# Expert stage: x transposed two groups ahead, scores and gate chain a block up, the next gates' broadcasts ahead of the output's store

## The chip, the core and the metric

The kernel runs on one core of a Trainium2 chip. The metric is the device time of one execution in microseconds (us); three runs of the kernel before took 799.59, 799.62 and 802.47 us, so the median is 799.62 us. The engines are PE (TensorE), DVE (VectorE), ACT (ScalarE), POOL (GpSimd) and SP (SyncE), which here only issues DMAs.

## The reference

64 sequences of 128 tokens with 128 channels go through a gated cross attention and then a gated mixture of experts. The change touches the second half only:

```python
x = x + tanh(g_ffn[0]) * ffn(layernorm(x), expert_sel, keys, values)
def ffn(x, expert_sel, keys, values):              # 32 experts of 64, the best 4 per token
    xt = x.reshape(-1, D)                          # 8192 tokens, D = 128
    gates = sigmoid(einsum('nd,ed->ne', xt, expert_sel))
    sel_val, sel_idx = top_k(gates, 4)
    gate_full = zeros_like(gates).at[rows, sel_idx].set(sel_val)
    scores = relu(einsum('nd,edf->nef', xt, keys)) * gate_full[:, :, None]
    return einsum('nef,efv->nv', scores, values)
```

All experts are computed for all tokens; a gate of zero takes out the experts that were not chosen.

## The kernel before, in words

The attention stage takes the first half of the time. The expert stage works on 16 groups of 512 tokens (4 sequences). A group has 16 blocks `f`; a block is two experts, 128 hidden units. For each block PE runs `up` (three f16 matmuls of 512 columns: high and low halves of x and keys, lines 516 to 518) into one of four PSUM banks, VectorE's `hidden` takes the relu and multiplies by the gates (line 970), ScalarE's `high` rounds the product to f16 (684), GpSimd subtracts to get the low half (1132), and PE's `down` (532 to 534) adds three more matmuls into the group's output. `down` trails `up` by four blocks (LAG), over the group's edge too.

Each engine has its own order, written out by hand in a function `body(i, f...)`, and between the blocks of group i the work for other groups is placed:

- For group i+1: PE turns x (`turn_x`, four f32 transposes, 478) into the PSUM bank `bank_xy`; ScalarE copies its f16 high half (`copy_x`, 666), VectorE subtracts for the low half (`low_x`, 912); PE computes the expert scores (`select`, twelve small matmuls, 491 to 493); ScalarE takes their exponential (`gate_exp`, 672); VectorE works through the sigmoid and the choice of four (`gates` to `gates_kept`, 922 to 961), spread over six blocks; PE transposes the gates (`turn_g`, 499), ScalarE copies them out (`copy_g`, 678).
- For group i-1: ScalarE scales the output (`copy_y`, 689), PE turns it (`turn_y`, 542, in the same bank as x), VectorE adds it to x (`residual`, 976).
- For group i+2: ScalarE normalizes x (`normed`, 659).

`hidden` needs each gate on 64 partitions. So SyncE's `spread` stores the group's gates to DRAM (315, 64 KB), waits until that has landed, and reads them back with a broadcast (324): eight chunks of two blocks, each two DMAs of 256 KB, 4 MB a group. A chunk is issued once `hidden` of the group before has used its place in `gates_wide`. `store` (329) writes a group's output, 256 KB. All these DMAs are issued by SyncE in one order, on one queue. Before the change, the order in its loop is `store` of group i-2, then `spread` of group i:

```python
            with sp.Fori(0, GROUPS // 2 - 1) as k:
                store(k * 2, 0)
                spread(k * 2 + 2, 0)
                store(k * 2 + 1, 1)
                spread(k * 2 + 3, 1)
```

Of the kernel before, what the change touches and what calls it, by code (L numbers as in the profile page):

```python
# [41 lines left out]
BLOCKS = EXPERTS * FE // P  # L42
TILES = 4
GROUPS = B // TILES
# [25 lines left out]
def build(nc, x, ctx_in, fside, mask, g_xattn, g_ffn, wq, bq, wk, bk, wv, bv, wo, bo,  # L70
          expert_sel, keys, values, ident_c, headmask_c, remmask_c, restart_c, fsideT, wv_strips, bv_strips,
          maskeye_c, maskeye_rem_c, out, gates_dram):
    with ExitStack() as stack:
# [174 lines left out]
        @block.sync  # L248
        def _(sp):
            sp.dma_start(x_all[:, 0:X_CUTS[1], :], x[:, 0:X_CUTS[1], :]).then_inc(x_in[0], 16)  # L250
            for dst, src in ((ident, ident_c), (wq_sb, wq), (wk_sb, wk), (wv_sb, wv), (wo_sb, wo),
                             (remmask, remmask_c), (headmask, headmask_c), (wv_st, wv_strips),
                             (maskeye, maskeye_c), (maskeye_rem, maskeye_rem_c)):
                sp.dma_start(dst[:], src).then_inc(weights_in, 16)
            column = lambda v: v.rearrange("(d a) -> d a", a=1)
            everywhere = lambda v, m: v.rearrange("(a d) -> a d", a=1).broadcast_to([P, m])
            sp.dma_start(bias_q[:], column(bq)).then_inc(small_in, 16)
            sp.dma_start(bias_k[:], column(bk)).then_inc(small_in, 16)
            sp.dma_start(bv_rows[:], everywhere(bv, D)).then_inc(small_in, 16)
            for e in range(2):  # L260
                sp.dma_start(bv_st[KMAIN * e:KMAIN * e + KMAIN, :],
                             bv_strips[e:e + 1, :].broadcast_to([KMAIN, HALF * STRIP])).then_inc(small_in, 16)
            sp.dma_start(bo_rows[:], everywhere(bo, D)).then_inc(small_in, 16)
            sp.dma_start(gates_in[:, 0:1], everywhere(g_xattn, 1)).then_inc(small_in, 16)
            sp.dma_start(gates_in[:, 1:2], everywhere(g_ffn, 1)).then_inc(small_in, 16)
            def load_ctx(u, slot):

                sp.dma_start(ctxT[:, slot, :], ctx_in[bass.ds(u, 1)].rearrange("o d k -> (o d) k")).then_inc(ctx_ld[slot], 16)

            def load_mask(u, p):  # L270

                sp.dma_start(mask_in[:, p, :], mask[bass.ds(u, 1)].rearrange("o k s -> (o k) s")).then_inc(mask_ld[p], 16)

            def load_g(u, p):

                sp.dma_start(prob_g[:, p, :], fside[bass.ds(u, 1)].rearrange("o s k -> (o s) k")).then_inc(g_ld[p], 16)

            def load_gT(u, p):

                sp.dma_start(probT[:, p, :], fsideT[bass.ds(u, 1)].rearrange("o k s -> (o k) s")).then_inc(gT_ld[p], 16)  # L280

            def reload(k, p, slot, with_ctx=True):

                sp.wait_ge(mask16_ready, k + 1)
                load_mask(k + 2, p)
                sp.wait_ge(w_ready, k + 1)
                load_g(k + 2, p)
                if with_ctx:
                    sp.wait_ge(v_done, k + 1)
                    load_ctx(k + RING4, slot)  # L290
                sp.wait_ge(d_copied, k + 1)
                load_gT(k + 2, p)

            load_ctx(0, 0)
            load_mask(0, 0)
            for u in range(1, RING4):
                load_ctx(u, u)
                if u == 1:
                    load_mask(1, 1)
                    load_g(0, 0)  # L300
                    load_gT(0, 0)
            load_g(1, 1)
            load_gT(1, 1)
            with sp.Fori(0, B // UNROLL - 1) as i:
                for j in range(UNROLL):
                    reload(i * UNROLL + j, j % 2, j)
            for k in range(B - UNROLL, B - 2):
                reload(k, k % 2, k % RING4, with_ctx=False)

            outr = out.rearrange("(g j) s d -> s g j d", j=TILES)  # L310

            def spread(i, p):

                sp.wait_ge(gates_copied, i + 1)
                sp.dma_start(gates_dram[p].rearrange("e j n -> j e n"),
                             gates_all[:]).then_inc(gates_stored, 16)
                sp.wait_ge(gates_stored, (i + 1) * 16)
                by_half = gates_dram[p].rearrange("(h f) j n -> h (f j n)", h=2)
                for c in range(BLOCKS // CUT):
                    cut = slice(c * CUT, (c + 1) * CUT)  # L320
                    after(sp, hid_ready, (i - 1) * BLOCKS + (c + 1) * CUT)
                    for h in range(2):
                        src = by_half[h:h + 1, c * CUT * GT:(c + 1) * CUT * GT].broadcast_to([FE, CUT * GT])
                        sp.dma_start(gates_wide[h * FE:(h + 1) * FE, cut, :].rearrange("p f n -> p (f n)"),
                                     src).then_inc(wide_in[c], 16)

            def store(i, p):
                sp.wait_ge(y_ready, i + 1)
                sp.dma_start(outr[:, bass.ds(i, 1)].rearrange("s g j d -> s (g j) d"), y_out[:, p]).then_inc(stored[p], 16)

            spread(0, 0)
            spread(1, 1)
            with sp.Fori(0, GROUPS // 2 - 1) as k:
                store(k * 2, 0)
                spread(k * 2 + 2, 0)
                store(k * 2 + 1, 1)
                spread(k * 2 + 3, 1)
            store(GROUPS - 2, 0)
            store(GROUPS - 1, 1)
            for p in range(2):  # L340
                sp.wait_ge(stored[p], 16 * (GROUPS // 2))
# [3 lines left out]
        def _(pe):  # L345
# [199 lines left out]
            def body(i, p):  # L545
                for f in range(BLOCKS):
                    up(i, f, p)
                    if f >= LAG:
                        down(i, f - LAG, p)
                    elif group(i - 1):  # L550
                        down(i - 1, BLOCKS + f - LAG, 1 - p)
                    if f == 6 and group(i - 1):
                        turn_y(i - 1)
                    if group(i + 1):
                        if f == 0:
                            turn_x(i + 1)
                        if f == 2:
                            select(i + 1, 1 - p)
                        if f == 10:
                            turn_g(i + 1)  # L560

            def extra(t):

# [11 lines left out]
                    turn_g(0)  # L575

            steps(pe, step, extra)
            bodies(pe, body)
            for f in range(BLOCKS - LAG, BLOCKS):
                down(GROUPS - 1, f, 1)  # L580
            turn_y(GROUPS - 1)
# [3 lines left out]
        def _(act):  # L585
# [76 lines left out]

            def copy_x(i, p):
                act.wait_ge(xt_done, i + 1)
                after(act, u_done, (i - 1) * BLOCKS + 1)
                act.copy(x2_hi[:, p, :], ps[:, bank_xy, :]).then_inc(xhi_ready, 1)

            def gate_exp(i):
# [21 lines left out]

            def body(i, p):
                for f in range(BLOCKS):
                    high(i, f)
                    if f == 4 and group(i - 1):
                        copy_y(i - 1, 1 - p)
                    if isinstance(i, int) and i == 0 and f == 4:
                        root(3, FIRST, B)
                    if group(i + 1):
                        if f == 0:
                            copy_x(i + 1, 1 - p)  # L700
                        if f == 2:
                            gate_exp(i + 1)
                        if f == 10:
                            copy_g(i + 1)
                    if group(i + 2):
                        if f == 13:
                            if isinstance(i, int) and i == 0:
                                act.wait_ge(offset_ready, 2)
                            normed(i + 2)
# [47 lines left out]
        def _(dve):  # L757
# [150 lines left out]

            def low_x(i, p):
                dve.wait_ge(xhi_ready, i + 1)  # L910
                after(dve, u_done, (i - 1) * BLOCKS + 1)
                dve.tensor_tensor(x2_lo[:, p, :], ps[:, bank_xy, :], x2_hi[:, p, :], ALU.subtract).then_inc(xlo_ready, 1)

            def chain(i, k):
# [64 lines left out]
            def body(i, p, uses):  # L979
                for f in range(BLOCKS):  # L980
# [7 lines left out]
                        rstd(3, rstd2, FIRST, B)  # L988
                        offsets(offset2, mean2, rstd2, FIRST, B, offset_ready)
                    if group(i + 1):  # L990
                        if f == 1:
                            low_x(i + 1, 1 - p)
                        if f == 3:
                            gates(i + 1)
                        if f == 4:
                            gates_top(i + 1)
                        if f == 5:
                            gates_against(i + 1)
                        if f == 6:
                            gates_more(i + 1)  # L1000
                        if f == 7:
                            gates_rank(i + 1)
                        if f == 8:
                            gates_kept(i + 1)

            def extra(t):
# [208 lines left out]
```

## Time and profile before

| | before |
|---|---|
| median of three runs | 799.62 us |
| the profiled execution | 800.97 us, span 799.1 us |
| PE busy | 725.5 us, 91% of the span |
| VectorE, ScalarE, GpSimd busy | 613.2, 550.4, 570.0 us |
| from the first hid of group 2 to that of group 15 | 302.21 us |

The span runs from the first instruction to the last of the profiled execution; the execution's own time has 1.87 us more around it. A busy share is an average over the attention and the expert stage, which have different limits; the expert stage begins at about 411 us. Matmuls are pipelined: a row gives one matmul 0.38 us, though the next starts 0.22 us later.

### The profile page before, as it was taken

What the parts mean: (1) busy time and instruction counts of PE and PEld (TensorE: products, weight loads), DVE (VectorE), ACT (ScalarE), POOL (GpSimd) and SP (SyncE); (2) the same over time, 40 slices, a digit from 0 to 9 for tenths busy, and PEclk for the clock granted to TensorE, in tenths of its full rate; (3) what the DMA queues carried; (4) which work ended last, traced back from release to release, by engine and by line L of the source; (5) the groups of instructions that cost most, each with busy time, mean ns of one, the idle gap of its engine ahead of it and who ended that gap; (6) DMA issues with size and microseconds to landing.
All of it is one profiled execution on the core that took longest, in us unless ns stands there. A gap on an engine that the chain in (4) does not pass through costs nothing.

```text
span 799.1 us, 22641 instructions
## 1 busy us (share of the span) xinstructions
PE 725.5 (91%) x6008; PEld 441.2 (55%) x6008; DVE 613.2 (77%) x1554; ACT 550.4 (69%) x1939; POOL 570.0 (71%) x805
## 2 busy tenths in 40 slices
PE   5849999999799999999857999999999999999997
PEld 4626777777567777777533444444444444444443
DVE  2668999999999999999838666667666666766654
ACT  2557999999799999999814655555555555555543
POOL 0327878878578778878606877788777778777786
PEclk8858999999899999999968999999999999999999
DMA  5532222222122222222026877787988777798774
GB/s 147 201 108 57 67 65 58 67 66 62 43 55 68 66 62 59 68 66 65 23 60 156 209 179 191 183 195 185 217 206 193 189 181 186 186 216 207 189 188 115
DMA packets 71556, 102.02 MB, mean 128 GB/s; under 512 B 18016, under 2 KB 54240, under 8 KB 71008
## 3 DMA queue, kind: packets, MB, share of 16 engines
q1 hardware_dynamic: 70512, 95.74, 49.5%
q10 hardware_dynamic: 1008, 5.85, 2.1%
q8 instruction: 17, 0.28, 0.2%
q14 instruction: 19, 0.16, 0.1%
HBM read 96.31 MB, written 5.24 MB: 127 GB/s over the span
## 4 chain that ended last, share of the span: by engine, by line
PE 42%; DVE 22%; DMA 10%; ACT 10%; issue 10%; SPq 2%; DVEq 1%; POOL 1%; ACTq 0%; POOLq 0%
DMA gates_wide<-gates_dram 6%; ACT soft L610 4%; PE ps L518 4%; PE ps L516 4%; PE ps L517 4%; DMA gates_dram<-gates_all 4%; PE ps L532 4%; PE ps L533 4%; PE ps L534 4%; DVE negmax L838 3%; PE ps L438 3%; DVE sums L822 3%; PE ps L367 2%; DVE hid L970 2%; DVE negmax L843 2%
## 5 line engine op out<-in xcount | busy, mean ns | idle before, releaser
L1132 POOL TENSOR_TENSOR hid_lo<-hid,hid_hi 128x512 f16<-128x512 f32 x256 | 293.0, 1158 | 96.6 <-ACT hid_hi L684 78.1
L684 ACT CAST hid_hi<-hid 128x512 f16<-128x512 f32 x256 | 156.5, 616 | 181.7 <-DVE hid L970 179.3
L970 DVE SCALAR_TENSOR_TENSOR hid<-ps,gates_wide 128x512 f32<-128x512 f32 x256 | 174.7, 689 | 118.9 <-PE ps L518 70.0
L610 ACT ACTIVATE soft<-ps,negmax 128x77 f32<-128x77 f32 x512 | 158.2, 336 | 8.3 <-DVE negmax L838 6.6
L1084 POOL TENSOR_TENSOR wmain<-soft,prob_g 128x512 f32<-128x512 f32 x64 | 76.1, 1189 | 78.1 <-ACT soft L610 67.5
L610 ACT ACTIVATION_READ_ACCUMULATOR soft<-ps,negmax 128x1 f32 x512 | 111.1, 217 | 0.0
L532 PE MATMUL ps<-hid_hi,values_hi 128*128 128x512 f16 x256 | 97.0, 379 | 1.4 <-POOL hid_lo L1132 1.4
L516 PE MATMUL ps<-x_hi,keys_hi 128*128 128x512 f16 x256 | 98.2, 383 | 0.1
L517 PE MATMUL ps<-x_lo,keys_hi 128*128 128x512 f16 x256 | 98.3, 384 | 0.0
L518 PE MATMUL ps<-x_hi,keys_lo 128*128 128x512 f16 x256 | 98.2, 384 | 0.0
L533 PE MATMUL ps<-hid_hi,values_lo 128*128 128x512 f16 x256 | 97.0, 379 | 0.0
L534 PE MATMUL ps<-hid_lo,values_hi 128*128 128x512 f16 x256 | 97.0, 379 | 0.0
L1103 POOL TENSOR_TENSOR kblk<-kT,headmask 128x308 f32<-128x308 f32 x64 | 45.1, 705 | 33.3 <-ACT kT L628 25.5
L838 DVE TENSOR_REDUCE negmax<-ps 128x4 f32<-128x308 f32 x128 | 55.0, 471 | 8.6 <-PE ps L377 7.2
L857 DVE TENSOR_TENSOR soft<-ps,negmax 128x308 f32<-128x308 f32 x128 | 54.7, 469 | 0.0
L843 DVE TENSOR_REDUCE negmax<-ps 128x4 f32<-128x308 f32 x128 | 54.7, 469 | 0.0
L367 PE MATMUL ps<-kblk,qT 32*128 32x308 f32 x512 | 52.0, 476 | 2.0 <-ACT soft L610 2.0
L822 DVE TENSOR_REDUCE sums<-soft 128x8 f32<-128x616 f32 x64 | 50.4, 787 | 2.4 <-ACT soft L653 0.4
L1091 POOL TENSOR_TENSOR wrem<-soft,prob_g 128x104 f32<-128x104 f32 x128 | 47.8, 395 | 0.0
L653 ACT ACTIVATE soft<-soft 128x616 f32<-128x616 f32 x64 | 46.5, 727 | 0.0
L408 PE MATMUL ps<-ident,soft 128*128 128x128 f32 x256 | 39.4, 277 | 6.0 <-ACT qT L631 6.0
L850 DVE TENSOR_TENSOR wT<-ps,probT 128x512 f32<-128x512 f32 x64 | 43.6, 681 | 0.1
(132 smaller groups left out, 1533.5 us busy)
## 6 DMA issues: line engine op xcount, KB each, us to landing
gates_wide<-gates_dram SPq DMA_DIRECT2D x256, 256.0 KB, 7.4
mask_in<-in_mask_BxSxS_ik SPq DMA_DIRECT2D x64, 128.0 KB, 2.1
ctxT<-in_ctx SPq DMA_DIRECT2D x64, 102.5 KB, 2.0
probT<-in_fsideT SPq DMA_DIRECT2D x64, 64.0 KB, 1.9
out<-keys_raw SPq DMA_DIRECT2D x16, 256.0 KB, 2.3
x_all<-in_x ACTq DMA_DIRECT2D x2, 1536.0 KB, 6.2
prob_g<-in_fside_BxSxS SPq DMA_DIRECT2D x64, 38.5 KB, 1.8
keys_raw<-in_L_ffn_keys ACTq DMA_DIRECT2D x1, 1024.0 KB, 5.2
```

Source lines behind the costliest of these rows:

```text
L516: pe.matmul(o, keys_hi[:, w], x2_hi[:, p, :], start=True, stop=False)
L517: pe.matmul(o, keys_hi[:, w], x2_lo[:, p, :], start=False, stop=False)
L518: pe.matmul(o, keys_lo[:, w], x2_hi[:, p, :], start=False, stop=True).then_inc(u_done, 1)
L532: pe.matmul(o, values_hi[:, w], hid_hi[:, s, :], start=(f == 0), stop=False)
L533: pe.matmul(o, values_lo[:, w], hid_hi[:, s, :], start=False, stop=False)
L534: pe.matmul(o, values_hi[:, w], hid_lo[:, s, :], start=False, stop=(f == BLOCKS - 1)).then_inc(down_done, 1)
L610: v = act.activation(soft[:, p, h * KEYS:(h + 1) * KEYS], ps[:, bank_lg[r], (h - 4 * r) * KEYS:(h - 4 * r + 1) * KEYS], ACT.Exp, bias=negm ...
L684: act.copy(hid_hi[:, f % RING, :], hid[:, f % LAG, :]).then_inc(hhi_ready, 1)
L838: dve.tensor_reduce(negmax[:, p, 4 * r:4 * r + 4], heads_of(ps[:, bank_lg[r], 0:4 * KEYS]), AX.X, ALU.max, negate=True).then_inc(max_ready ...
L970: dve.scalar_tensor_tensor(hid[:, f % LAG, :], ps[:, bank_u[f % UP], :], 0.0, gates_wide[:, f, :], ALU.max, ALU.mult).then_inc(hid_ready, 1)
L1084: pool.tensor_tensor(wmain[:].rearrange("p c (e k) -> p c e k", e=2), pairs(0)[:, :, KREM:KREM + P].rearrange("p c (e k) -> p c e k", e=2) ...
L1132: pool.tensor_tensor(hid_lo[:, f % RING, :], hid[:, f % LAG, :], hid_hi[:, f % RING, :], ALU.subtract).then_inc(hlo_ready, 1)
```

## The change

SyncE no longer waits for an output before it spreads the next gates: the output of group i-2 is stored inside `spread(i)`, after the fifth of the eight chunks. PE turns x of group i+2 at the end of group i's blocks, where it turned x of group i+1 in block 0 (group 1's x is still turned in block 0 of group 0). `copy_x` comes ahead of block 0's `high`, `low_x` after block 0's `hidden`. `select`, `gate_exp`, the six parts of the chain, `turn_g` and `copy_g` all come one block earlier, `normed` two blocks earlier. PE's loop covers groups 3 to 12 and not 3 to 14; the others are written out.

```diff
@@ -309,7 +309,7 @@
 
             outr = out.rearrange("(g j) s d -> s g j d", j=TILES)
 
-            def spread(i, p):
+            def spread(i, p, and_store=False):
 
                 sp.wait_ge(gates_copied, i + 1)
                 sp.dma_start(gates_dram[p].rearrange("e j n -> j e n"),
@@ -323,6 +323,8 @@
                         src = by_half[h:h + 1, c * CUT * GT:(c + 1) * CUT * GT].broadcast_to([FE, CUT * GT])
                         sp.dma_start(gates_wide[h * FE:(h + 1) * FE, cut, :].rearrange("p f n -> p (f n)"),
                                      src).then_inc(wide_in[c], 16)
+                    if and_store and (c + 1) * CUT == 10:
+                        store(i - 2, p)
 
             def store(i, p):
                 sp.wait_ge(y_ready, i + 1)
@@ -331,10 +333,8 @@
             spread(0, 0)
             spread(1, 1)
             with sp.Fori(0, GROUPS // 2 - 1) as k:
-                store(k * 2, 0)
-                spread(k * 2 + 2, 0)
-                store(k * 2 + 1, 1)
-                spread(k * 2 + 3, 1)
+                spread(k * 2 + 2, 0, and_store=True)
+                spread(k * 2 + 3, 1, and_store=True)
             store(GROUPS - 2, 0)
             store(GROUPS - 1, 1)
             for p in range(2):
@@ -551,13 +551,15 @@
                         down(i - 1, BLOCKS + f - LAG, 1 - p)
                     if f == 6 and group(i - 1):
                         turn_y(i - 1)
+                    if isinstance(i, int) and i == 0 and f == 0:
+                        turn_x(1)
                     if group(i + 1):
-                        if f == 0:
-                            turn_x(i + 1)
-                        if f == 2:
+                        if f == 1:
                             select(i + 1, 1 - p)
-                        if f == 10:
+                        if f == 9:
                             turn_g(i + 1)
+                    if group(i + 2) and f == BLOCKS - 1:
+                        turn_x(i + 2)
 
             def extra(t):
 
@@ -575,7 +577,13 @@
                     turn_g(0)
 
             steps(pe, step, extra)
-            bodies(pe, body)
+            for i in range(3):
+                body(i, i % 2)
+            with pe.Fori(1, GROUPS // 2 - 2) as k:
+                body(k * 2 + 1, 1)
+                body(k * 2 + 2, 0)
+            for i in range(GROUPS - 3, GROUPS):
+                body(i, i % 2)
             for f in range(BLOCKS - LAG, BLOCKS):
                 down(GROUPS - 1, f, 1)
             turn_y(GROUPS - 1)
@@ -662,7 +670,7 @@
 
             def copy_x(i, p):
                 act.wait_ge(xt_done, i + 1)
-                after(act, u_done, (i - 1) * BLOCKS + 1)
+                after(act, u_done, (i - 1) * BLOCKS)
                 act.copy(x2_hi[:, p, :], ps[:, bank_xy, :]).then_inc(xhi_ready, 1)
 
             def gate_exp(i):
@@ -690,20 +698,20 @@
 
             def body(i, p):
                 for f in range(BLOCKS):
+                    if f == 0 and group(i + 1):
+                        copy_x(i + 1, 1 - p)
                     high(i, f)
                     if f == 4 and group(i - 1):
                         copy_y(i - 1, 1 - p)
                     if isinstance(i, int) and i == 0 and f == 4:
                         root(3, FIRST, B)
                     if group(i + 1):
-                        if f == 0:
-                            copy_x(i + 1, 1 - p)
-                        if f == 2:
+                        if f == 1:
                             gate_exp(i + 1)
-                        if f == 10:
+                        if f == 9:
                             copy_g(i + 1)
                     if group(i + 2):
-                        if f == 13:
+                        if f == 11:
                             if isinstance(i, int) and i == 0:
                                 act.wait_ge(offset_ready, 2)
                             normed(i + 2)
@@ -908,7 +916,7 @@
 
             def low_x(i, p):
                 dve.wait_ge(xhi_ready, i + 1)
-                after(dve, u_done, (i - 1) * BLOCKS + 1)
+                after(dve, u_done, (i - 1) * BLOCKS)
                 dve.tensor_tensor(x2_lo[:, p, :], ps[:, bank_xy, :], x2_hi[:, p, :], ALU.subtract).then_inc(xlo_ready, 1)
 
             def chain(i, k):
@@ -988,19 +996,19 @@
                         rstd(3, rstd2, FIRST, B)
                         offsets(offset2, mean2, rstd2, FIRST, B, offset_ready)
                     if group(i + 1):
-                        if f == 1:
+                        if f == 0:
                             low_x(i + 1, 1 - p)
+                        if f == 2:
+                            gates(i + 1)
                         if f == 3:
-                            gates(i + 1)
+                            gates_top(i + 1)
                         if f == 4:
-                            gates_top(i + 1)
+                            gates_against(i + 1)
                         if f == 5:
-                            gates_against(i + 1)
+                            gates_more(i + 1)
                         if f == 6:
-                            gates_more(i + 1)
+                            gates_rank(i + 1)
                         if f == 7:
-                            gates_rank(i + 1)
-                        if f == 8:
                             gates_kept(i + 1)
 
             def extra(t):
```

## Rows read from the trace of the kernel before

**Rows 1.** The page's busy us, share of the span and instructions by engine.

```profile
PE 725.5 (91%) x6008; PEld 441.2 (55%) x6008; DVE 613.2 (77%) x1554; ACT 550.4 (69%) x1939; POOL 570.0 (71%) x805
```

**Rows 2.** Busy time by stage: us, each engine (instructions), PEclk, DMA share, GB/s.

```profile
445.67:470.05 24.38, 23.19 (x123) 10.99 (x121) 15.63 (x33) 13.82 (x25) 18.57 (x17) 1.00 0.80 190
470.05:772.26 302.21, 287.46 (x1518) 138.41 (x1516) 201.99 (x416) 161.40 (x308) 238.29 (x208) 1.00 0.82 195
```

**Rows 3.** PE's waits, 470.05 to 772.26: total us, times, longest.

```profile
PE ps L491 <- ACT x_hi L666: 8.2, 7, 1.5
PE ps L491 <- DVE x_lo L912: 6.6, 6, 1.3
```

**Rows 4.** PE in order of time, 664 to 692: start, us, line, tile.

```profile
664.24 0.60 PE L542 MATMUL ps<-ident,keys_raw 128*128 128x128 f32 x4
...
669.85 0.27 PE L499 MATMUL ps<-ident,gsel 128*128 128x128 f32 x1
...
676.44 0.38 PE L516 MATMUL ps<-x_hi,keys_hi 128*128 128x512 f16 x1
...
680.54 0.38 PE L534 MATMUL ps<-hid_lo,values_hi 128*128 128x512 f16 x1
682.20 0.19 PE L491 MATMUL ps<-sel_hi,x_hi 128*128 128x32 f16 x1 [1.28 <-DVE x_lo L912]
...
687.69 0.60 PE L542 MATMUL ps<-ident,keys_raw 128*128 128x128 f32 x4
```

**Rows 5.** The chain of waits, 664 to 712: start, us, what.

```profile
671.38 2.78 DMA gates_dram<-gates_all
...
674.79 4.43 DMA gates_wide<-gates_dram
...
680.69 0.56 ACT x_hi L666
681.27 0.70 DVE x_lo L912
...
687.85 0.44 PE ps L542 x4
```

**Rows 6.** ScalarE in order of time, 664 to 692.

```profile
670.66 0.27 ACT L678 ACTIVATE gates_all<-ps 128x128 f32<-128x128 f32 x1
```

**Rows 7.** SyncE's DMA issues in order of time, 664 to 692.

```profile
670.87 0.40 SPq L329 DMA_DIRECT2D out<-keys_raw  x1
```

**Rows 8.** The chain of waits over the span, three landings of the gates' store.

```profile
411.30 2.51 DMA gates_dram<-gates_all
...
438.44 2.56 DMA gates_dram<-gates_all
...
508.37 3.32 DMA gates_dram<-gates_all
```

**Rows 9.** DMA share (and GB/s) in 0.25 us slices, 666:676 and 686:696.

```profile
DMA  9997999999999888410000069982222000000025
GB/s 246 262 246 164 229 229 262 229 229 262 262 229 229 197 213 180 82 33 0 0 0 0 0 186 293 285 275 43 70 88 68 4 0 0 0 0 0 0 82 246
...
DMA  9999999999999999999999999798641100000899
```

**Rows 10.** Output stores: landing min/median/max; DMA from 784 us, slices of 0.38 us.

```profile
DMA to landing us min/median/max: 2.3/2.3/3.7
...
DMA  9999999997200000000000000000000000088400
...
out<-keys_raw SPq DMA_DIRECT2D x2, 256.0 KB, 3.0
```

**Rows 11.** PE and VectorE at the first groups, in order of time.

```profile
423.45 0.18 PE L491 MATMUL ps<-sel_hi,x_hi 128*128 128x32 f16 x1 [7.80 <-issue]
...
425.25 0.69 DVE L970 SCALAR_TENSOR_TENSOR hid<-ps,gates_wide 128x512 f32<-128x512 f32 x1 [1.31 <-PE ps L518]
```

**Rows 12.** ScalarE in order of time, in group 1.

```profile
449.49 1.28 ACT L672 ACT_TABLE_LOAD   x1
```

## The prediction

> **What bounds the kernel now.** I read the page's busy shares first: PE is busy 91% of the span, far above every other engine [rows 1], so time can only come out of PE's gaps or out of PE's own work. The change touches the expert stage alone, so next the table by stage: from the first hid of group 2 to that of group 15 there are 13 groups in 302.21 us, 23.25 us each, at a granted clock of 1.00; the group before them took 24.38 us [rows 2]. Then PE's waits inside those 13 groups: only two rows, both at the scores' first matmul (L491), 8.2 us and 6.6 us, 13 waits in all [rows 3]. So PE stops once a group, at `select`.
>
> PE's order in one group gives its own floor. From one turn of y to the next is 687.69 - 664.24 = 23.45 us. The last matmul before `select` starts at 680.54, a running PE starts the next one 0.22 later, and `select` starts at 682.20: a hole of 1.44 us [rows 4]. Without it the group would take 22.0 us. That is the floor as long as PE issues the same instructions.
>
> Why the hole: the chain of waits runs in a circle. The store of the gates to DRAM lands 2.78 us after its issue at 671.38, the first broadcast 4.43 us after 674.79, at 679.22; then hid 0 and hid 1, the copy of x_hi (0.56), x_lo (0.70), and only then `select` [rows 5]. PE finished the up block that hid 0 reads at about 676.44 + 0.65 = 677.1 [rows 4], so the gates are some 2.1 us late. PE does not stop for that itself (`down` trails by four blocks); it stops because x_lo stands behind hid 0 and hid 1 in VectorE's order. From `select` PE needs eight blocks to the turn of the gates, and the circle closes. It is a latency loop of 23.3 us around a PE that needs 22.0.
>
> **The change, part by part.**
>
> *Gate chain a block up.* Scores move from block 2 to 1, VectorE's chain and the turn of the gates (10 to 9) with them. The distance from `select` to the turn stays eight blocks, but from the turn to the next group's first up block there are now six blocks, not five. A block is (676.44 - 669.85 - 0.11) / 5 = 1.30 us [rows 4]; the 0.11 is the turn of the gates, by its distance to the next matmul.
>
> *x two groups ahead.* The four transposes cost PE 0.44 us as the turn of y does [rows 5], once a group before and after: no gain on PE. What goes is the copy of x_hi between hid 0 and x_lo, and hid 1: from the landing at 679.22 to `select` at 682.20 are now 2.98 us; they become 0.1 to wake VectorE, 0.69 for one hid [rows 11], 0.70 for x_lo and the 0.23 between x_lo's end (681.97) and `select`: 1.7 us [rows 4, 5]. The copy is hidden behind the first up block of the new group, where ScalarE would wait for hid 0. If that cover went, it would cost back 0.56 a group.
>
> *SyncE's order.* The output's store is issued at 670.87 for 0.40 us and the gates' store only at 671.38, though their copy ended at 670.66 + 0.27 = 670.93 [rows 5 to 7]. Without it I take 671.05: 0.3 earlier. The gates' landing becomes that of the two stores that had no output store ahead, 2.51 and 2.56 us, instead of 2.78 [rows 8]. With the 3.32 seen once the slack below is gone for that group.
>
> *The sum for a group*, counted from the start of the turn of the gates: copy done 1.08, issue 1.2, landed 3.75, first broadcast issued 4.4 (674.79 is 0.63 after the landing at 674.16), landed 8.8 us. PE: 0.11 + 6 x 1.30 + 0.44 + 0.65 = 9.0, the end of the up block that hid 0 reads. `select` comes two `down` and one `up` later, at 10.9, and wants the gates landed by 10.9 - 1.7 = 9.2. They land 0.4 us before they would stall PE. So the hole closes and PE's 22.0 us takes over as the bound.
>
> *The DMA queue, late next.* All of it is one queue. A group's broadcasts start to flow about 4.2 us after the gates' store is issued (675.6 by the slices) and run at full share until some 693.25, the last engine until 694.0: 17.7 to 18.4 us. The output's store is 1.0 us of bytes (four slices near 290 GB/s) [rows 9]; now it stands between the fifth and sixth chunk. So the stream ends 4.0 + 18.7 = 22.7 to 4.0 + 19.4 = 23.4 us after the gates' store. At a period of 22.0 the next gates' store is issued before that. It needs about 0.9 us to reach the engines (670.87 to the first bytes at 671.75 [rows 7, 9]), that is 22.9, so it is held by 0 to 0.5 us, against a slack of 0.4. The trace does not show an output store inside the stream, nor a gates' store behind it. For the first the bounds are 0 and 3.7 us, the landing of the one output store issued while broadcasts still ran (the first of the last two, whose median is 3.0), against 2.3 for the median of all [rows 10]; I take the 1.0 us of bytes, since that stream kept its full share until 787 [rows 10]. For the second: 0, and 3.7 - 2.3 = 1.4 us; I take 0.1 a group, because most of the wait falls under the launch.
>
> The Trainium skill, "DMA: Bandwidth & Descriptors", section "Queues, rings and completion order", says that each DMA engine consumes a queue's descriptors in ring order. By that rule alone the gates' store waits for every byte issued before it, and the group would be the 22.9 us of the first rival; the 3.7 us store agrees with the rule, the 0.9 us launch says how much of it is hidden.
>
> The sixth to eighth chunks land 1.0 us later behind the store. They arrive every 17.7 / 8 = 2.2 us where PE uses one every 2 x 1.30 = 2.6, so by the sixth there are 2 us to spare. The store in turn waits for a residual that VectorE does at block 10, before that point is reached.
>
> *Costs taken as nothing.* `normed` at block 11 instead of 13: ScalarE is busy 161.4 of 302.21 us [rows 2]; bounds 0 and 0.1 a group. PE's loop has one turn fewer and two more bodies written out: the same instructions; bounds -0.3 and +1 us in all. The transposes at a group's end wait for x2 of block 11 and a residual of block 10, both over 2 us old by then.
>
> *The first groups.* At the start PE stands 7.80 us before the first `select`, because x_lo comes after a variance on VectorE; now it directly follows hid 0 and `select` comes at about 420.2 instead of 423.45, 3.2 us earlier. But the variance still stands before hid 2, and of VectorE's time only the 1.31 us wait for PE is free [rows 11]. Bounds 0 and 3.2; I take 1.5, near the free wait. Group 1 loses its hole too but keeps a table load of 1.28 us on ScalarE in its gate chain [rows 12]: of 24.38 - 22.0 = 2.4 us I take half, 1.2; bounds 0 and 2.4.
>
> *Total.* 13 x (23.25 - 22.1) = 14.95, + 1.5 + 1.2 = 17.6 us. The profiled execution took 800.97 us (span 799.1 and 1.87 around it), so it would be 783.4; the median of the runs is 1.35 below it, 799.62, and the same difference gives **782.0 us**.
>
> **Rivals.** (1) The DMA queue becomes the bound: nothing of the gates' store overlaps the stream before it, and a group is 4.0 + 17.9 + 1.0 = 22.9 us. For it: the stream is at full share already, 82% of the stage [rows 2]. Against: the 0.9 us launch overlaps anyway. Gain 13 x 0.35 + 2.7 = 7.3: 792.3 us. (2) The change doesn't do what it says: the gates arrive no earlier against PE (a landing near 3.3 each group [rows 8], and copy or issue later by as much), `select` at block 1 sees the same lateness with one block less to absorb it, and only the start gains: about 797.5 us. Against: the landing in the steady groups is 2.78 [rows 5], and nothing in the copy or the issue is slower than before. (3) Slower: the output's store holds the broadcasts for its 3.7 us landing instead of 1.0 of bytes. The queue's loop is then 4.0 + 17.9 + 3.7 - 0.9 = 24.7 us, against 23.25 now; it decides from 2.3 us of holding. Cost 13 x 1.45 - 2.7 = 16: 815.8 us. For it: one row. Against: that same stream showed no gap [rows 10].
>
> **How the numbers follow.** Forecast 0.75, rival 1 0.13, rival 2 0.06, rival 3 0.06. A measurement of this kernel tells about 0.5% (4 us) from no change; so faster holds the forecast and rival 1, less a little of rival 1's upper end, 0.87; same 0.07; slower 0.06. The forecast's own range is 777 (no stall left: 13 x 1.25 + 3.2 + 2.4 = 21.9, to 777.7) to 789 (0.6 of stall a group). The stated range takes in rival 1: 776 to 793.
>
> **What would show it.** Right: PE's waits at L491 nearly gone; from turn of y to turn of y 22.0 to 22.2 us; hid 0 within 0.4 us of its up block; the gates' store issued some 1.2 us after the turn. Rival 1: L491 still waits for x_lo 0.5 to 1 us, gates' store landing over 3 us, DMA share near 1 with no empty slices. Rival 3: gaps in the broadcast stream at the store and hid waiting at blocks 10 to 14. The prediction is wrong if the period stays above 22.5 us, or if another wait of PE (turns of x or y, `down`) takes the hole's place.

## The result, and the profile after

The changed kernel takes 779.15 us in the median of four runs (777.51 to 781.72), the kernel before 799.85 us, also of four: a ratio of 0.974, 95% interval 0.970 to 0.977. Forecast were 782.0 us and the range 776 to 793. The profiled execution took 777.51 us (span 775.6).

The table by stage, from the first hid of group 1, of group 2 and of the last group, the columns as in [rows 2]:

```profile
439.51:461.58 22.07, 21.86 (x116) 10.44 (x115) 15.51 (x32) 13.82 (x25) 17.84 (x17) 1.00 0.89 202
461.58:747.19 285.61, 285.61 (x1518) 139.16 (x1517) 200.71 (x416) 162.39 (x308) 238.01 (x209) 1.00 0.87 206
```

The 13 groups take 285.61 us, 22.0 each (the last one 21.4), against 302.21 [rows 2], and PE is busy for all of it. The list of PE's waits in that stretch has no row at all, where before it had the 13 waits at the scores [rows 3]. The chain of waits of the same stretch holds PE alone:

```profile
by line: PE ps L532 15.8%; PE ps L516 15.8%; PE ps L533 15.7%; PE ps L518 15.7%; PE ps L534 15.7%; PE ps L517 15.7%; PE ps L542 2.0%; PE ps L478 1.8%; PE ps L499 0.5%; PE ps L492 0.5%; PE ps L493 0.5%; PE ps L491 0.4%
```

One group on PE, in order of time, against [rows 4]:

```profile
606.44 0.27 PE L499 MATMUL ps<-ident,gsel 128*128 128x128 f32 x1
...
614.32 0.60 PE L478 MATMUL ps<-ident,x 128*128 128x128 f32 x4
614.76 0.38 PE L516 MATMUL ps<-x_hi,keys_hi 128*128 128x512 f16 x1
...
617.13 0.38 PE L534 MATMUL ps<-hid_lo,values_hi 128*128 128x512 f16 x1
617.35 0.18 PE L491 MATMUL ps<-sel_hi,x_hi 128*128 128x32 f16 x1
```

The scores start 0.22 us after the last matmul ahead of them (617.35 after 617.13); in [rows 4] that was 1.66. The same group on SyncE, against [rows 7], and on VectorE:

```profile
607.54 0.57 SPq L315 DMA_DIRECT2D gates_dram<-gates_all  x1
610.12 6.34 SPq L324 DMA_DIRECT2D gates_wide<-gates_dram  x10
616.67 0.44 SPq L331 DMA_DIRECT2D out<-keys_raw  x1
617.22 3.90 SPq L324 DMA_DIRECT2D gates_wide<-gates_dram  x6
```

```profile
615.79 0.69 DVE L978 SCALAR_TENSOR_TENSOR hid<-ps,gates_wide 128x512 f32<-128x512 f32 x1 [1.22 <-POOL hid_lo L1140]
616.40 0.68 DVE L920 TENSOR_TENSOR x_lo<-ps,x_hi 128x512 f16<-128x512 f32 x1
```

The gates' store is issued 1.10 us after the turn of the gates, the first broadcast 2.58 us after that. Its second half, issued at 610.70, took 4.3 us, so the gates were there at 615.0, 8.6 us after the turn; hid 0 started at 615.79. The spare time in this group is about 0.75 us; over the 13 groups of this trace and of two more of the same kernel it is 0.35 to 1.12, as the second half takes 4.0 to 4.8 us to land. (The row blames GpSimd, whose block in question was done two microseconds earlier; hid 0 starts 0.2 us later after its up block than its neighbours do, which stays unexplained.)

The first two traces differ by 23.5 us, the medians by 20.7. Part of the former lies ahead of anything edited: the first hid came at 414.08 and not 418.60. The first run below shows that this is chance.

### The profile page after: what moved, and what is told of

It is laid out like the page before. It is cut to its first block, busy times and chain, and to the rows that moved or that the text cites. A ratio compares the mean times of both kernels' runs of the same rounds, so it can differ in the third digit from the quotient of the medians.

```text
span 775.6 us, 22583 instructions
## 1 busy us (share of the span) xinstructions
PE 717.9 (93%) x6008; PEld 438.2 (56%) x6008; DVE 611.4 (79%) x1554; ACT 552.6 (71%) x1939; POOL 570.6 (74%) x805
## 4 chain that ended last, share of the span: by engine, by line
PE 58%; DVE 19%; ACT 9%; issue 7%; DMA 3%; SPq 1%; DVEq 1%; POOL 0%; ACTq 0%; POOLq 0%
PE ps L532 7%; PE ps L516 7%; PE ps L534 7%; PE ps L518 7%; PE ps L533 7%; PE ps L517 7%; ACT soft L618 5%; DVE negmax L846 3%; PE ps L438 3%; DVE sums L830 3%; PE ps L367 2%; DVE negmax L851 2%; PE ps L397 2%; PE ps L449 2%; PE ps L416 2%
```

## Experiments

The period in what follows is the distance between the first and the 14th turn of y, over 13: 23.31 us before (454.48 to 757.47), 22.01 after.

**The two kernels again.** No edit.

> The changed kernel once more, to see what of its gain lies ahead of the expert stage. In the first pair of traces the changed kernel's first hid came 4.5 us earlier (414.08 against 418.60), of which 1.8 us stood at the third sequence, 1.1 more by the 32nd and 1.6 between the last softmax and the first hid, though nothing there was edited. Theory 'chance': these 4.5 us vary from execution to execution, the stage period is 22.0 us again, the first hid falls anywhere from 413 to 419, the time is 777 to 782 us. Rival 'effect of the edit': the first hid falls at 414 again within 0.5 us.

> The kernel before once more, one look. Theory 'chance' of the changed kernel's repeat: the last softmax and the first hid fall at other times than 395.0 and 418.6 by up to a few us; the stage period is 23.25 again. Rival 'effect of the edit': 395.0 and 418.6 again within 0.5 us.

The first hid of the changed kernel, then of the kernel before, in these executions:

```profile
415.78 0.69 DVE L978 SCALAR_TENSOR_TENSOR hid<-ps,gates_wide 128x512 f32<-128x512 f32 x1 [7.82 <-DMA gates_wide<-gates_dram]
```

```profile
414.36 1.29 DVE L970 SCALAR_TENSOR_TENSOR hid<-ps,gates_wide 128x512 f32<-128x512 f32 x2 [7.69 <-DMA gates_wide<-gates_dram]
```

So the kernel before can be as early as the changed one was; chance. The spans 778.7 and 797.8 are 19.1 us apart, the times 778.2 (the median of four; ratio 0.975, 0.972 to 0.977) and 799.7 (one run). Period 22.01 again, and 23.50 for the kernel before, where 23.25 was expected: its period is not quite constant either.

**SyncE's old order in the changed kernel.**

```diff
-                spread(k * 2 + 2, 0, and_store=True)
-                spread(k * 2 + 3, 1, and_store=True)
+                store(k * 2, 0)
+                spread(k * 2 + 2, 0)
+                store(k * 2 + 1, 1)
+                spread(k * 2 + 3, 1)
```

> The changed kernel with SyncE's old order (output's store, then the gates). Theory 'loop': what matters is the length of the loop gates' landing -> x_lo -> scores -> eight blocks -> turn of the gates -> landing, against PE's 22.0 us. In the changed kernel the first chunk lands at about 615.0 and hid 0 starts at 615.79, so the loop is some 0.75 us shorter than PE's 22.0; the old order adds 0.43 us to the issue and 0.3 to the landing, 0.75 together: the loop is 22.0, the period 22.0 to 22.1 and the time 779 to 781 us. Rival 'the new order is needed' (hid 0 already waits for the gates, no slack): period 22.75, 13 to 14 groups at 0.75, about 789 us. The prediction's own slack of 0.4 us would give 22.3 and 784 us.

Measured: 796.15 us, ratio 0.997 (0.995 to 1.000), period 23.35. Nearly the whole gain is gone, which neither theory had. SyncE, VectorE's residual and hid 0, and PE's scores in one group, whose turn of the gates starts at 593.62:

```profile
596.05 0.40 SPq L331 DMA_DIRECT2D out<-keys_raw  x1
596.57 0.58 SPq L315 DMA_DIRECT2D gates_dram<-gates_all  x1
599.44 8.79 SPq L324 DMA_DIRECT2D gates_wide<-gates_dram  x14
```

```profile
595.19 0.68 DVE L986 TENSOR_TENSOR keys_raw<-ps,x_all 128x512 f32<-128x512 f32 x1
...
604.31 0.69 DVE L980 SCALAR_TENSOR_TENSOR hid<-ps,gates_wide 128x512 f32<-128x512 f32 x1 [2.56 <-DMA gates_wide<-gates_dram]
```

```profile
605.70 0.18 PE L493 MATMUL ps<-sel_hi,x_hi 128*128 128x32 f16 x1 [1.01 <-issue]
```

The gates' store now comes 2.95 us after the turn, not 1.10: the output's store ahead of it waits for the residual of block 10, which ends at 595.87, while the turn stands in block 9. In the kernel before, residual and turn stood in the same block, and that wait cost next to nothing.

**The same, with the residual two blocks earlier.** It separates that wait from the bytes of the output ahead of the gates.

```diff
-                    if f == 10 and group(i - 1):
+                    if f == 8 and group(i - 1):
                         residual(i - 1, 1 - p, uses)
```

> The run with SyncE's old order in the changed kernel, with one more edit: VectorE's residual of the group before stands in block 8 instead of 10. Theory 'the wait inside the store': in that run SyncE issued the gates' store 2.94 us after the turn of the gates, because the output's store ahead of it waits for the residual of block 10, which starts 1.57 us after a turn that now stands in block 9; with the residual in block 8 the output's store is issued before the gates are copied, the gates' store again 1.1 us after the turn, period 22.0 to 22.1, 778 to 781 us. Rival 'the bytes ahead of it' (256 KB of output in the queue in front of the gates hold their landing by about 1 us): gates' store issued at 1.1, but hid 0 still late, period 22.4 or more, 784 us or more.

Measured: 779.27 us, ratio 0.975 (0.973 to 0.977), period 22.01. The wait it was; 256 KB of output ahead of the gates cost nothing when they are issued 1.4 us earlier:

```profile
610.29 0.39 SPq L331 DMA_DIRECT2D out<-keys_raw  x1
611.67 0.58 SPq L315 DMA_DIRECT2D gates_dram<-gates_all  x1
```

**The gate chain in its old blocks.** Each of `select`, `gate_exp`, the six parts of the chain, `turn_g` and `copy_g` one block later:

```diff
-                        if f == 1:
+                        if f == 2:
                             select(i + 1, 1 - p)
-                        if f == 9:
+                        if f == 10:
                             turn_g(i + 1)
...
```

> The changed kernel with scores, gate chain and the turn of the gates in their old blocks (2, 3 to 8, 10); x two groups ahead and SyncE's new order stay. Theory 'loop': the scores and the turn keep their distance of eight blocks, so the loop has the same length and only its phase against PE moves; hid 0 starts about 0.55 us later than its up block allows, PE does not stop, period 22.0, time 779 to 780 us. Rival 'one block of lead' (the prediction's wording: the gates have six blocks instead of five to come back): 1.3 us less lead, 0.75 of it covered, period 22.5 us and 786 us; without any slack 23.3 and 797 us.

Measured: 782.52 us, ratio 0.981 (0.976 to 0.986), period 22.18, most groups 22.0 and some up to 22.8. The loop theory holds at the scores (PE never waits there), and misses what comes next. One of the long groups, VectorE, then ScalarE, then PE:

```profile
597.43 0.69 DVE L978 SCALAR_TENSOR_TENSOR hid<-ps,gates_wide 128x512 f32<-128x512 f32 x1 [1.81 <-DMA gates_wide<-gates_dram]
...
600.58 1.29 DVE L978 SCALAR_TENSOR_TENSOR hid<-ps,gates_wide 128x512 f32<-128x512 f32 x2 [1.25 <-DMA gates_wide<-gates_dram]
...
603.78 0.69 DVE L978 SCALAR_TENSOR_TENSOR hid<-ps,gates_wide 128x512 f32<-128x512 f32 x1 [0.22 <-DVE ps L932]
```

```profile
604.58 0.62 ACT L692 CAST hid_hi<-hid 128x512 f16<-128x512 f32 x1 [1.82 <-DVE hid L978]
605.11 0.68 ACT L697 ACTIVATE keys_raw<-ps,y_scale 128x512 f32<-128x512 f32 x1
```

```profile
605.84 0.66 PE L542 MATMUL ps<-ident,keys_raw 128*128 128x128 f32 x4 [0.50 <-ACT keys_raw L697]
```

Late gates push hid 0 to 4 back; ScalarE's copy of y stands behind the high half of block 4, and PE's turn of y in block 6 waits for that copy. The block of lead is what keeps this second path off PE.

**x one group ahead** (scores a block up and SyncE's new order stay).

```diff
-                    if isinstance(i, int) and i == 0 and f == 0:
-                        turn_x(1)
                     if group(i + 1):
+                        if f == 0:
+                            turn_x(i + 1)
...
-                    if group(i + 2) and f == BLOCKS - 1:
-                        turn_x(i + 2)
...
+                    high(i, f)
                     if f == 0 and group(i + 1):
                         copy_x(i + 1, 1 - p)
-                    high(i, f)
```

> The changed kernel with x turned one group ahead again: transposes in block 0, the copy of x_hi behind block 0's high, x_lo in block 0; chain a block up and SyncE's new order stay. Theory 'loop': hid 0 -> high -> copy of x_hi -> x_lo -> scores stands in the loop again, 2.95 us for 1.65: loop 21.25 + 1.3 = 22.55 us, PE stops about 0.5 us a group before the scores, time 786 us. Rival 'one block of lead': the block shift carries the gain, period 22.0 to 22.1, time 779 to 781 us.

Measured: 792.33 us, ratio 0.992 (0.989 to 0.996), period 22.77. PE's waits between 480 and 720 us:

```profile
PE ps L491 <- DVE x_lo L918: 3.6, 5, 0.8
PE ps L491 <- issue: 3.4, 6, 0.6
```

The hole at the scores is back, 0.6 us in 11 groups. It is the theory's side, but the period is longer than its 22.55 us and the reason is another: the gates are not late here. In the steady groups hid 0 starts 0.60 us after the last matmul of its up block has started, as in the changed kernel (once 0.65), with the gates there 0.1 us or more before. The path from hid 0 over `high` and the copy of x_hi to x_lo is simply longer than the two blocks that PE has before the scores in block 1:

```profile
602.53 0.69 DVE L918 TENSOR_TENSOR x_lo<-ps,x_hi 128x512 f16<-128x512 f32 x1 [1.24 <-ACT x_hi L672]
```

**SyncE's order alone, in the kernel before** (the first diff of this section the other way round, with the output's store inside `spread`).

> The kernel before with SyncE's new order alone. Theory 'loop': the loop loses 0.43 us at the issue and 0.3 at the landing, period 23.25 - 0.75 = 22.5 us, PE still stops about 0.6 us a group before the scores, time 799.8 - 13.5 x 0.75 = 789.7 us. Rival 'only the issue' (the landing does not get shorter, as the store now shares the queue with the broadcasts): period 22.85, 794 us. Rival 'the store in the stream holds the chunks': period 23.25 or more, 800 us or more.

Measured: 787.37 us, ratio 0.983 (0.980 to 0.986), period 22.58: the issue 1.10 us after the turn instead of 1.53, and the broadcast 2.56 us after that instead of 2.89, are both kept. The loop theory holds (22.5 us and 789.7 said). What is left of the hole between 480 and 720 us:

```profile
PE ps L491 <- DVE x_lo L912: 3.0, 6, 0.7
PE ps L491 <- issue: 1.4, 4, 0.5
PE ps L491 <- ACT x_hi L666: 0.8, 1, 0.8
```

**x two groups ahead alone** (the changed kernel with the edits of the old SyncE order and of the old chain blocks together).

> The kernel before with x turned two groups ahead alone (transposes at the end of the group, copy of x_hi ahead of block 0's high, x_lo in block 0, normed in block 11); gate chain in its old blocks, SyncE's old order. Theory 'loop': the loop loses 1.3 us: 23.25 - 1.3 = 21.95, just PE's own 22.0; period 22.0 to 22.1, 779 to 781 us, so that this one part gives nearly all of the gain. Rival 'every part is needed': the gain is shared out, period 22.5 or more, 786 us or more.

Measured: 790.33 us, ratio 0.989 (0.985 to 0.993), period 22.59. The rival held. PE's waits between 480 and 720 us:

```profile
PE ps L544 <- ACT keys_raw L699: 3.8, 9, 0.9
PE ps L493 <- DVE x_lo L922: 0.2, 1, 0.2
```

The scores no longer wait; the turn of y does, by the path of the run with the chain in its old blocks, with gates that come later still.

**The output written twice.** A second copy to a spare tensor behind each output store inside `spread`: 256 KB more in the queue a group.

> The changed kernel; each output stored inside the broadcasts is written a second time to a spare tensor right behind (256 KB more in the queue a group, about 1.0 us of bytes). Theory 'the queue is the next bound': from one gates' store's bytes to the next are 2.35 us of hand-over, 19.1 us of stream: 21.45 us against PE's 22.0; with 1.0 more 22.45 us, so period 22.4 to 22.5 and about 785 us. Rival 'there is room' (the DMA engines are idle 13% of the stage, 2.9 us a group): period 22.0, 779 us. The rival of the prediction in which a store costs its landing (2.3 us and more): period 23.8 or more, 804 us.

Measured: 780.71 us, ratio 0.975 (0.972 to 0.978), period 22.07. There is room, but little: 11 of the 13 periods are 22.0, the first is 22.48 and the eighth 22.33. Towards the eighth the first broadcast follows the gates' store later from group to group, 2.59, 2.58, 2.73, 2.77, 2.88, 2.96 and then 3.41 us, where it is 2.55 to 2.58 in the steady groups of the changed kernel; there hid 0 is late:

```profile
612.11 0.58 SPq L316 DMA_DIRECT2D gates_dram<-gates_all  x1
615.52 6.23 SPq L325 DMA_DIRECT2D gates_wide<-gates_dram  x10
```

```profile
620.71 0.69 DVE L980 SCALAR_TENSOR_TENSOR hid<-ps,gates_wide 128x512 f32<-128x512 f32 x1 [1.58 <-DMA gates_wide<-gates_dram]
```

So with 1.0 us more of bytes the gates' store begins to be held behind the stream, and a queue with twice the output needs about as long for a group as PE. The Trainium skill ("DMA: Bandwidth & Descriptors", section "Queues, rings and completion order") says that descriptors are consumed in ring order on each DMA engine; the 3.41 us agree with it. In the changed kernel the 2.55 to 2.58 us show no such hold.

**A faster version: the last statistics in the first wait.** The 40 sequences' variance, root and offsets move from blocks 1 to 5 of group 0 ahead of its first hid, where VectorE and ScalarE wait for the first gates.

```diff
+                    if isinstance(i, int) and i == 0 and f == 0:
+                        root(3, FIRST, B)
                     high(i, f)
...
-                    if isinstance(i, int) and i == 0 and f == 4:
-                        root(3, FIRST, B)
...
+                if isinstance(i, int) and i == 0:
+                    dve.wait_ge(bn2_ready, B)
+                    variance(3, bn2, mean2, FIRST, B)
+                    rstd(3, rstd2, FIRST, B)
+                    offsets(offset2, mean2, rstd2, FIRST, B, offset_ready)
                 for f in range(BLOCKS):
                     hidden(i, f)
...
```

> The changed kernel with the last layernorm statistics (variance, root, rstd, offsets of 40 sequences) moved from blocks 1 and 5 of group 0 ahead of its first hid, where VectorE and ScalarE wait 7.5 and 5.4 us for the first gates. Theory 'the first group is bound by VectorE': variance 2.8 us, the wait for the root 1.2 and rstd 2.4 leave VectorE's path there; PE's waits for hid_lo (0.32, 0.30) and for the gates' selection (2.69) in group 0 go: first to second group 25.4 -> 22.3 us, the time 3 us below the changed kernel's: about 776 us. Rival 'it does not fit': the statistics take 7 us and more (a table load of 1.3 us and the waits between small instructions), so hid 0 starts as much later as the group gets shorter: no change within 0.5 us.

> The changed kernel on the same chip as the version with the early statistics, for the comparison of the two: 779 us, period 22.0.

Measured: 774.54 us, ratio to the kernel before 0.969 (0.966 to 0.972), beside 778.22 us and 0.974 (0.972 to 0.976) for the changed kernel on the same chip: 3.7 us less, and the fastest kernel here. PE's waits in the first group, of the changed kernel (its first trace) and of this one:

```profile
PE ps L491 <- issue: 5.5, 1, 5.5
PE ps L499 <- DVE gsel L969: 2.7, 1, 2.7
PE ps L532 <- POOL hid_lo L1140: 0.6, 2, 0.3
```

```profile
PE ps L491 <- issue: 6.0, 1, 6.0
```

The statistics fit: the last of them is done at 415.8, the gates come at 417.8.

```profile
415.61 0.20 DVE L814 SCALAR_TENSOR_TENSOR offset<-mean,rstd 128x40 f32<-128x40 f32 x1
417.87 0.69 DVE L978 SCALAR_TENSOR_TENSOR hid<-ps,gates_wide 128x512 f32<-128x512 f32 x1 [2.06 <-DMA gates_wide<-gates_dram]
```

The wait at the turn of the gates (2.3 us in the trace on the same chip) is only a part of it: group 0 takes 22.66 us here and 26.69 there. The rest is TensorE's clock. From that turn to the next turn of x PE is busy throughout in each of these rows (columns as in [rows 2]), of the changed kernel's first trace, of its trace beside this version, and of this version:

```profile
429.89:437.82 7.93, 7.93 (x37) 3.72 (x38) 4.92 (x8) 5.72 (x12) 7.84 (x8) 1.00 0.26 72
430.80:440.42 9.62, 9.62 (x38) 4.15 (x39) 4.92 (x8) 5.92 (x12) 8.32 (x9) 0.82 0.40 107
431.36:439.24 7.88, 7.88 (x38) 3.67 (x37) 4.16 (x7) 5.24 (x11) 6.47 (x6) 1.00 0.46 119
```

In the middle row the granted clock is 0.82 in the mean, so it was in part at the lower of its two levels (1.2 of 2.4 GHz), and the same work takes 1.7 us longer. PE had stood 2.3 us just before. In the first row it had stood 2.7, and the clock did not fall; why it fell in one execution and not in the other stays open.

## Why the prediction was right

**What bound it.** Right: a latency loop through the gates around a PE that needs 22.0 us. PE's floor, read from one hole in [rows 4], came out to the hundredth (22.01).

**The sum for a group.** Right in its end, with terms a little too long: issue 1.10 us after the turn (1.2 said), gates landed 8.6 (8.8), to spare 0.75 in the group shown (0.4). What the sum calls the first broadcast, issued at 674.79, is the second half of the first chunk; the landing that it leads to is the right one. The 0.1 us of stall allowed for a group was not needed: 13 groups brought 302.21 - 285.61 = 16.6 us (14.95 said), and 305.04 - 285.61 = 19.4 in the repeats, where the kernel before was slower.

**The first groups.** Group 0 brought 27.07 - 25.43 = 1.6 us (1.5 said), but that hit is luck: in the repeats it took 27.20 us before and 26.69 after, a gain of 0.5, since the clock fell behind the turn of the gates as in the middle row of the last experiment (0.82 over 9.63 us), which the prediction did not reckon with. Group 1 brought 2.3 (2.2 in the repeats), where I took half of it, 1.2: the mis-sized term. The table load is still there, but it no longer reaches PE. The end gives 1.6 us back in this count (26.79 to 28.39 us from the last group's first hid), since that hid is on time now while PE's end is where it was; the prediction left this term out. The sum is 19.0 us in the stage for the 17.6 of the forecast. In the repeats it is 20.5, and the medians differ by 20.7; the repeats' spans differ by 19.1 only because the kernel before came 1.4 us earlier to its first hid there. So the total came closer than its terms: the prediction gave too little to the 13 groups and to group 1, and left out what the end costs.

**What each part is worth** was worked out wrongly. The prediction gave SyncE's order 0.3 us at the issue and 0.2 at the landing, read where residual and turn share a block. It missed that the chain moved a block up runs past the residual that the output's store waits for; without the new order the chain's lead is lost in SyncE, as the first and second edits show. And it gave the copy of x_hi as a gain by itself; alone it uncovers the turn of y. By periods: before 23.3 to 23.5; SyncE's order alone 22.6; x ahead alone 22.6; both 22.2; scores a block up with SyncE's order 22.8; scores a block up with x ahead 23.35; all three 22.0. Scores a block up alone was not run.

**The rivals.** The queue as the bound and the store that costs its landing did not come (22.07 us even with twice the output). Nor did the one in which the change does not do what it says: the gates are there before hid 0 needs them.

## What to carry to other kernels

Where one engine stops once a round and a long latency closes a loop around it, find its own time for a round first: it is what the round falls to, and parts whose savings add up to more than the hole pay only up to it. Before an instruction is moved earlier, look at what stands ahead of its follower on every queue, the DMA-issuing one too: a wait there that costs nothing today, because it ends at the same moment, is exposed by the move. And a wait at the start of a stage is the place for work that delays the stage's first round.

## What was not expected of the hardware

A 256 KB output store put among the broadcasts landed in 7.9 us in the median, where it took 2.3 alone [rows 10], and PE lost nothing by it: the landing time of this store, inside a stream, was no measure of what it cost. The same bytes twice a group cost 0.06 us of period.
